# Second expert stage: the 1/std and the shift applied by VectorE to the down product, with W2 centred beforehand

## The edit

The normalising pass over the hidden rows, (h - mu)/std, is gone. The mean is taken out by centring W2 once: each W2 column, multiplied by g1, loses its mean over the 512 hidden units. TensorE works on the ReLU output itself, and VectorE multiplies the down product by 1/std and adds the shift row; a ReLU by ScalarE follows. The one-row shift matmul is gone. The shift and the column means come from a two-row matmul ahead of the stage, go through DRAM and come back on all 128 partitions. VectorE centres W2, in 32 passes during the attention of the first four pairs; GpSimd's 32 scaling passes are gone. The 1/std values have four buffers in place of two. Expert numbers are loaded into registers for four tiles at a time. ScalarE's order within a step changes. The diff, cut to its core:

```diff
@@ -90,8 +91,8 @@
         more = wreg[:, 0:NT * D].rearrange("p (n d) -> p n d", n=NT)
         rows1 = sb("rows1", [2 * E * HC, P])
         cols1 = sb("cols1", [P, 2 * E * HC])
-        g1_col = cols1[:, 0:E * HC]
-        be1_col = cols1[:, E * HC:]
+        g1_of = cols1[:, 0:E * HC].rearrange("p (e c) -> p c e", e=E)
+        fold_cols = cols1[:, :].rearrange("p (a k) -> p k a", a=2)
         wqkv0 = sb("wqkv0", [P, 3, P])
         raw1_all = sb("raw1_all", [P, 3 * PAIRS * P])
         raw1 = raw1_all[:, :].rearrange("p (n a c) -> p n a c", n=3, a=PAIRS)
...
-        shift_row = raw1_all[0:1, 2 * E * D:].rearrange("p (e d) -> p e d", e=E)
+        shift_rep = raw1_all[:, 2 * E * D:].rearrange("p (e d) -> p e d", e=E)
         wo_w = sb("wo_w", [P, PAIRS, D])
...
@@ -657,20 +661,17 @@
             nc.tensor.matmul(bank[par][:, :], xsT[:, par, :], of_expert(up_w), start=True, stop=True).then_inc(M0.u, 1)
 
         def pe_hidden(pe, m, j, par):
-            pe.wait_ge(m.h, j + 1)
+            pe.wait_ge(m.h if m is M0 else m.relu, j + 1)
             pe.wait_ge(m.hte, j)
             for c in range(HC):
                 mm = nc.tensor.transpose(bank[4][:, bass.ts(c, P)], hh[:, par, bass.ts(c, P)], ident[:, :])
             mm.then_inc(m.ht, 1)
 
-        def pe_down(pe, m, j, par, weights, shift=None):
+        def pe_down(pe, m, j, par, weights):
             pe.wait_ge(m.hte, j + 1)
-            pe.wait_ge(m.ye if m is M0 else m.yr, j)
+            pe.wait_ge(m.ye if m is M0 else m.yz, j)
             for c in range(HC):
-                mm = nc.tensor.matmul(bank[5][:, 0:D], hT[:, par, c, :], weights(c), start=(c == 0),
-                                      stop=(c == HC - 1 and shift is None))
-            if shift is not None:
-                mm = nc.tensor.matmul(bank[5][:, 0:D], ones_f[:, :], shift, start=False, stop=True)
+                mm = nc.tensor.matmul(bank[5][:, 0:D], hT[:, par, c, :], weights(c), start=(c == 0), stop=(c == HC - 1))
             mm.then_inc(m.dn, 1)
 
         def pe_down0(pe, j, par, e):
...
@@ -859,13 +860,32 @@
 
 
         def run1(eng, step, first, stop):
-            j = loops(eng, step, first, ((4, TILES1 - 4, 4, True),))
-            while j < stop:
-                step(j, j % 2, None)
+
+            def of(j, k, i=None):
+                step(j, k % 2, k % 4, j // 4 if i is None else i)
+
+            j = first
+            while j < 4:
+                of(j, j)
                 j += 1
+            with eng.Fori(1, TILES1 // 4 - 1) as i:
+                for k in range(4):
+                    of(4 * i + k, k, i)
+            for j in range(TILES1 - 4, stop):
+                of(j, j)
 
         def ok1(j):
             return in_range(j, TILES1)
+
+        UP, OUT, BIAS = range(3)
+
+        def quads(eng, i, first):
+
+            loaded = nc.values_load_multi_w_load_instructions(
+                quads1[0:1, bass.ds(i, 1), first:first + 2, :].rearrange("p a w k -> p (a w k)"),
+                engines=[eng], min_val=0, max_val=E - 1,
+                skip_runtime_bounds_check_because=CLAMPED)[1]
+            return {first: loaded[0:4], first + 1: loaded[4:8]}
 
         def moe1_pe(pe):
             def rows(j, par):
...
+
+            held = {}
+
+            def step(j, s, q, i):
+
                 if ok1(j):
                     pe_hidden(pe, M1, j, s)
+                    if q == 0:
+                        held.update(quads(PE_ENGINE, i, UP))
+                    e_up, e_down = held[UP][q], held[OUT][q]
+                else:
+                    e_down = pe_expert(pe, expert1, j - 1, E - 1) if ok1(j - 1) else None
+                    e_up = pe_expert(pe, expert1, j + 3, E - 1) if ok1(j + 3) else None
                 if ok1(j + 4):
                     rows(j + 4, s)
                 if ok1(j - 1):
@@ -901,18 +926,21 @@
             run1(pe, step, -4, TILES1 + 1)
 
         def moe1_act(act):
-            def step(j, s, kind):
-                if not isinstance(j, int) or -1 <= j < TILES1 + 2:
-
-                    act.wait_ge(M1.var, j + 2)
-                    nc.scalar.activation(hsd[:, s, :], hmv[:, s, :, 1], ACT.Sqrt, bias=eps[:, :]).then_inc(M1.sd, 1)
+            def step(j, s, q, i):
                 if ok1(j):
                     act.wait_ge(M1.ht, j + 1)
                     if not isinstance(j, int) or j >= 2:
                         act.wait_ge(M1.dn, j - 1)
                     nc.scalar.activation(hT[:, s, :, :].rearrange("p c t -> p (c t)"), bank[4][:, :], ACT.Copy).then_inc(M1.hte, 1)
+                if not isinstance(j, int) or -1 <= j < TILES1 + 2:
+
+                    act.wait_ge(M1.var, j + 2)
+                    nc.scalar.activation(hsd[:, s, :], hmv[:, s, :, 1], ACT.Sqrt, bias=eps[:, :]).then_inc(M1.sd, 1)
                 if ok1(j + 2):
                     act.wait_ge(M1.add, j + 3)
+                    if not isinstance(j, int) or j >= 0:
+                        act.wait_ge(M1.ht, j + 1)
+                        act.wait_ge(M1.stat, j + 1)
                     nc.scalar.activation(hh[:, s, :], sg[:, s, :], ACT.Relu).then_inc(M1.relu, 1)
                 if ok1(j + 4):
                     act.wait_ge(M1.xt, j + 5)
...
@@ -920,24 +948,21 @@
                         act.wait_ge(M1.u, j + 3)
                     nc.scalar.activation(xsT[:, s, :], bank[6][:, 0:P], ACT.Copy).then_inc(M1.xe, 1)
                 if ok1(j - 1):
-                    act.wait_ge(M1.dn, j)
-                    if not isinstance(j, int) or j >= 3:
-                        act.wait_ge(M1.yg, j - 2)
-                    nc.scalar.activation(yb[:, 1 - s, :], bank[5][:, 0:D], ACT.Relu).then_inc(M1.yr, 1)
-                if ok1(j + 1):
-                    act.wait_ge(M1.sh, j + 2)
-                    v = hh[:, 1 - s, :]
-                    nc.scalar.activation(v, v, ACT.Identity, bias=hsh[:, s:s + 1], scale=hrs[:, s, 0:1]).then_inc(M1.h, 1)
+                    act.wait_ge(M1.yz, j)
+                    nc.scalar.activation(yb[:, 1 - s, :], yb[:, 1 - s, :], ACT.Relu).then_inc(M1.yr, 1)
             run1(act, step, -4, TILES1 + 2)
 
         def expert_of(eng, j):
             return eng.value_load(expert1[0:1, bass.ds(j, 1)], min_val=0, max_val=E - 1)
 
         def moe1_dve(dve):
-            def step(j, s, kind):
+            held = {}
+
+            def step(j, s, q, i):
                 h, y = ok1(j + 1), ok1(j - 2)
-
-                e = expert_of(dve, j + 2) if ok1(j + 2) else None
+                if not ok1(j):
+                    e = expert_of(dve, j + 2) if ok1(j + 2) else None
+                    e_out = expert_of(dve, j - 1) if ok1(j - 1) else None
                 if not isinstance(j, int) or -1 <= j < TILES1 + 2:
 
                     if h:
@@ -947,9 +972,13 @@
                         dve.wait_ge(M1.yr, j - 1)
                         i1 = nc.vector.bn_stats(hst[:, s, 1, :], yb[:, s, :])
                     i1.then_inc(M1.stat, 1)
+                    if ok1(j):
+                        if q == 0:
+                            held.update(quads(DVE_ENGINE, i, OUT))
+                        e, e_out = held[BIAS][q], held[OUT][q]
                     dve.wait_ge(M1.stat, j + 2)
                     if not isinstance(j, int) or j >= 4:
-                        dve.wait_ge(M1.yn, j - 3)
+                        dve.wait_ge(M1.ym, j - 3)
                     nc.vector.memset(turnstile[:, 2:3], 0.0)
                     if h:
                         i1 = nc.vector.bn_aggr(hmv[:, s, 0, :], hst[:, s, 0, :])
@@ -964,27 +993,37 @@
                                             ALU.add).then_inc(M1.add, 1)
                 if not isinstance(j, int) or -1 <= j < TILES1 + 2:
                     dve.wait_ge(M1.sd, j + 2)
-                    nc.vector.reciprocal(hrs[:, s, :], hsd[:, s, :]).then_inc(M1.rst, 1)
+                    nc.vector.reciprocal(hrs[:, q, :], hsd[:, s, :]).then_inc(M1.rst, 1)
                     dve.wait_ge(M1.rst, j + 2)
-                if h:
-                    nc.vector.scalar_tensor_tensor(hsh[:, s:s + 1], hmv[:, s, 0, 0:1], -1.0, hrs[:, s, 0:1], ALU.mult,
-                                                   ALU.mult).then_inc(M1.sh, 1)
+                if ok1(j - 1):
+                    dve.wait_ge(M1.dn, j)
+                    if not isinstance(j, int) or j >= 3:
+                        dve.wait_ge(M1.yg, j - 2)
+                    nc.vector.scalar_tensor_tensor(yb[:, 1 - s, :], bank[5][:, 0:D], hrs[:, (q + 2) % 4, 0:1],
+                                                   shift_rep[:, bass.ds(e_out, 1), :].rearrange("p a d -> p (a d)"),
+                                                   ALU.mult, ALU.add).then_inc(M1.yz, 1)
             link(dve, nc.vector.memset(hmv[:, :, :, :], 1.0))
             run1(dve, step, -3, TILES1 + 2)
 
         def moe1_pool(pool):
-            def step(j, s, kind):
-
-                e = expert_of(pool, j)
+            held = []
+
+            def step(j, s, q, i):
+
+                if q == 0:
```

(115 more changed lines are left out.)

## The computation

```python
def _layernorm(h, g, b):
    mu = h.mean(axis=-1, keepdims=True)
    var = ((h - mu) ** 2).mean(axis=-1, keepdims=True)
    return (h - mu) * jax.lax.rsqrt(var + EPS) * g[:, None, :] + b[:, None, :]
...
h = jnp.einsum('td,edf->etf', xt, W1) + b1[:, None, :]
h = _layernorm(jax.nn.relu(h), g1, be1)
y = jnp.einsum('etf,efd->etd', h, W2) + b2[:, None, :]
y = _layernorm(jax.nn.relu(y), g2, be2)
```

## The kernel as it stood

| | value |
|---|---|
| time, median of 3 runs | 722.83 us (721.95 to 724.39) |
| time of the profiled execution | 723.69 us |
| its span in the profile | 721.8 us |
| TensorE busy | 671.6 us (93%) |
| VectorE busy | 503.7 us (70%) |
| ScalarE busy | 440.8 us (61%) |
| GpSimd busy | 207.3 us (29%) |
| share of the chain that ended last | PE 71%, DVE 10%, issue 7%, ACT 6%, POOL 3% |

### One profiled run, no edit

One profiled execution on the slowest core, in us unless ns is written; L12 is line 12 of the kernel. 1 busy time (PEld: TensorE's weight loads), 2 busy tenths in 40 slices (PEclk: granted clock), 3 DMA queues, 4 the chain that ended last, 5 costly groups with the idle time before them and its releaser, 6 DMA issues.

```text
span 721.8 us, 16636 instructions
## 1 busy us (share of the span) xinstructions
PE 671.6 (93%) x4556; PEld 433.6 (60%) x4557; DVE 503.7 (70%) x1859; ACT 440.8 (61%) x1173; POOL 207.3 (29%) x349
## 2 busy tenths in 40 slices
PE   5999999996898999999998799999979999999996
PEld 2666777664465565656565466666656565656563
DVE  6664555477467988787878566666647888787885
ACT  4333434453555666676766687787757676766754
POOL 1062000283170057400000055555557781000000
PEclk9999999999899999999999999999999999999999
DMA  9971111117400001100000011111101100000011
GB/s 300 279 225 40 41 45 40 30 42 244 172 1 0 2 34 53 41 0 0 0 0 0 26 45 40 40 44 40 30 26 53 52 12 0 0 0 0 1 30 30
DMA packets 47566, 37.18 MB, mean 52 GB/s; under 512 B 4833, under 2 KB 41505, under 8 KB 47394
## 3 DMA queue, kind: packets, MB, share of 16 engines
q1 hardware_dynamic: 44018, 30.14, 13.9%
q0 software_dynamic: 3072, 6.30, 2.9%
q10 hardware_dynamic: 432, 0.20, 0.1%
HBM read 24.30 MB, written 12.32 MB: 51 GB/s over the span
## 4 chain that ended last, share of the span: by engine, by line
PE 71%; DVE 10%; issue 7%; ACT 6%; POOL 3%; DMA 2%; DVEq 0%; ACTq 0%; SPq 0%; POOLq 0%
PE bank L441 9%; PE bank L670 8%; PE bank L391 7%; PE bank L345 7%; PE bank L404 6%; PE bank L663 5%; PE bank L880 4%; PE bank L364 4%; PE bank L454 3%; DVE prT L419 3%; PE bank L657 3%; PE bank L673 2%; PE bank L655 2%; ACT pr L511 2%; PE bank L687 2%
## 5 line engine op out<-in xcount | busy, mean ns | idle before, releaser
L511 ACT ACTIVATE pr<-sm,nmax 128x128 f32<-128x128 f32 (+3 forms) x272 | 150.0, 553 | 122.4 <-DVE nmax L566 121.9
L566 DVE CUSTOM_DVE_ANT_0 sm<-bank,maskw 128x128 f32<-128x128 f32 (+3 forms) x272 | 122.5, 487 | 13.8 <-issue 10.7
L404 PE MATMUL bank<-ident,pr 128*128 128x128 f32 x680 | 109.4, 286 | 16.3 <-DVE prT L419 7.1
L404 PEld LDWEIGHTS bank<-ident,pr 128*128 128x128 f32 x680 | 74.4, 142 | 61.8 <-DVE nmax L566 34.3
L577 DVE TENSOR_SCALAR pr<-pr,rinv 128x128 f32<-128x128 f32 (+3 forms) x272 | 99.8, 407 | 5.1
L391 PE MATMUL bank<-kT,qT 64*64 64x128 f32 (+3 forms) x1024 | 100.1, 462 | 0.0
L441 PE MATMUL bank<-prT,vv 128*64 128x128 f32 (+3 forms) x512 | 76.0, 439 | 0.0
L670 PE MATMUL bank<-wreg,hT 128*128 x496 | 66.1, 276 | 1.1 <-ACT ys L811 0.6
L441 PEld LDWEIGHTS bank<-prT,vv 128*64 128x64 f32 x512 | 35.4, 136 | 51.3 <-issue 46.7
L670 PEld LDWEIGHTS bank<-wreg,hT 128*128 128x128 f32 x496 | 60.2, 192 | 1.7 <-issue 1.5
L981 POOL TENSOR_TENSOR yb<-yb,hmv 128x128 f32<-128x128 f32 x40 | 16.0, 401 | 148.7 <-DVE hrs L967 148.6
(11 more groups left out here) (199 smaller groups left out, 1162.0 us busy)
## 6 DMA issues: line engine op xcount, KB each, us to landing
xs<-sorted SPq DMA_DIRECT2D x62, 64.0 KB, 1.7
made<-ys SPq DMA_DIRECT2D x62, 64.0 KB, 1.5
sorted<-zeros SPq DMA_DIRECT2D x1, 2560.0 KB, 16.2
wreg<-in_L_ffn_W_dram SPq DMA_DIRECT2D x1, 2048.0 KB, 10.4
wreg<-in_L_ffn_b_dram SPq DMA_DIRECT2D x1, 2048.0 KB, 14.9
wreg<-in_L_ffn_w_gate_dram SPq DMA_DIRECT2D x1, 1792.0 KB, 8.8
wreg<-in_L_ffn_w_up_dram SPq DMA_DIRECT2D x1, 1792.0 KB, 13.2
wreg<-in_L_ffn_w_down_dram SPq DMA_DIRECT2D x7, 256.0 KB, 7.5
```

What stands on the lines that cost most here:

```text
L404: mm = nc.tensor.transpose(bank[4 + g % 2][:, at:at + P], pr[:, par, h, q_off(qt) + kt * P:q_off(qt) + (kt + 1) * P], ident[:, :])
L511: nc.scalar.activation(pr[:, par, h, q_off(qt):q_off(qt) + n], sm[:, qt % 2, h, 0:n], ACT.Exp, bias=nmax[:, par, c:c + 1], scale=-1.0, acc ...
L566: nc.vector.tensor_tensor_reduce(sm[:, qt % 2, h, 0:n], scores_at(qt, h), maskw[:, T - n:T], A.scale, 3e38, ALU.add, ALU.min, nmax[:, par, ...
```

## Measured

The edit saved 3.0% of the run time.

| | before | after |
|---|---|---|
| time, median of 4 runs | 722.54 us (721.95 to 724.39) | 701.14 us (699.3 to 701.41) |
| ratio | | 0.9698, 95% interval 0.9674 to 0.9722 |
| span of the profiled execution | 721.8 us | 699.3 us |

The kernel got 3.0% faster. The profiled executions can be cut at the first output projection of the second attention, and at the first and the last bias add of the expert stage (line 963 before, line 992 after).

A forecast was written before the change was run, and what follows sets the result against it. The prediction took TensorE's work and the wait for ScalarE's normalising pass to bound the second expert stage. From 722.8 us it took 17 us off there and added 3 us elsewhere: 709 us, range 702 to 717.

The forecast's parts named there:

- the term "+ 3": Outside the second expert stage: 2 us for VectorE's centring passes in attention plus 1 us waiting for GpSimd's last rows.
- TensorE gives up 0.42 us a tile for the shift matmul: Second expert stage: removing the one-row shift matmul, from 511.77 to the up matmul at 512.19, frees 0.42 us per tile.
- 2.70 us a tile, 17 us in all: Second expert stage: each of 40 tiles falls from about 3.13 to 2.70 us, 0.43 us less, 17 us in total.
- Two things close the loop: Second expert stage: nearly full TensorE and transposes waiting for ScalarE's 0.80 us normalising pass set the 3.13 us tile.
- VectorE has some 2.2 us of work, under 2.70: Second expert stage: VectorE's 2.02 us per tile plus the new 282 ns scale-and-shift work still fits under 2.70 us.
- the way to the slower side: Second expert stage: VectorE's statistics chain with register loads becomes a 3.1 us loop, centring paid fully: 731 us; slower 0.06.
- TensorE busy 17.64 of 18.00 us, so almost nothing to give back: Second expert stage: TensorE's busy reading before the change leaves it almost no time of its own to give back.
- Centring 2 us, 1 us for VectorE's wait for GpSimd's last rows: Attention, outside the stage: 32 centring passes, 9 us of work mostly hidden behind TensorE, cost 2 us; the wait costs 1 us.

## Review

### Why the prediction was wrong

The main cause of the measured 21 us is the expert stage, 18.4 us over 39 steps, 3.13 to 2.66 us a tile. In the kernel before, TensorE's work and ScalarE's normalising pass held the tile together: the pass was on the chain in one turn of four, and in the others its lateness stretched TensorE's transposes from 0.44 to 0.66 us. Close behind stood a third limit, VectorE's stream with a register load in each step, and the change moved all three at once. Shown by parts: in the kernel before, the shift matmul left out alone gave 7.1 us in the stage, the normalising pass left out alone 8.0 us, both together only 8.3 us, and in all three the full pipeline then kept 3.00 us a tile. The kernel after, with only VectorE's loads put back, two in each step one by one, took 741.39 us. That it was the loads that lifted the third limit rests on this run and on the chain; the kernel before with both parts left out and its loads taken four tiles at a time was not run, and ScalarE's new order and the four buffers of 1/std were not tried alone.

- *"709 us, range 702 to 717", faster.* Measured 701.14 us: the direction held, the time lies below the range. The step that failed is the term "+ 3" outside the stage (2 us for centring, 1 us for a wait of VectorE). In its place the profiles show -4.1 us (-3.2 ahead of the first output projection, +1.2 from there to the stage, -2.1 behind it). That is 7 of the 8 us missed; the stage, with 18.4 for 17 us, is the rest. The two costs in the term were about right; savings outside the stage were put at nothing without a reason, and they are larger (the last point of this list).
- *TensorE gives up 0.42 us a tile for the shift matmul.* Right: put back into the kernel after, it takes 0.41 us of TensorE's chain.
- *2.70 us a tile, 17 us in all.* Measured 2.66 us and 18.4 us, but for another reason. I took 2.70 for what TensorE needs; by estimate it needs 2.49 us (2.90 with the shift matmul put back, less 0.41), as the transposes then start under the up matmul. The 2.66 us is VectorE's and ScalarE's: bias add, ReLU, statistics, 2.60 us, with 2.97 each fourth tile for the loads. That the two come out alike is luck. The step of 3.13 us that I started from was also one of the shorter ones of its round of four, which is 3.20 us on average.
- *Two things close the loop.* There was a third right behind. With the shift matmul and the normalising pass both removed the kernel still took 711.95 us, 2.92 us a tile, held by VectorE's stream.
- *VectorE has some 2.2 us of work, under 2.70.* The sum is nearly right: 15.11 us busy in 18 is 2.23 us a tile, though the new pass takes 350 ns and not 282 (and ScalarE came to 1.8 us a tile, not 1.7). The inference from it is not, since busy time leaves out the register loads. With one load a step, VectorE's stream took 2.92 us at about 2.0 us busy. I named register loads only for the way to the slower side. That way was real (3.61 us a tile) and the change had closed it by taking four tiles' numbers in one load (0.60 us) placed behind the statistics, where it costs about 0.37 us in four tiles. The Trainium skill, "Perfetto Trace Analysis", section "Sequencer Loop", says that a sequencer pushes engine instructions into a queue and executes control instructions itself; these traces agree, with 1.1 us of VectorE idle behind two loads.
- *TensorE busy 17.64 of 18.00 us, so almost nothing to give back.* The same reading stands in the kernel after (39.23 of 40), where TensorE has slack. The profile's ends of matmuls are modelled, and a slack as small as this doesn't show in them; the chain told the limit. A larger one does show: with the shift matmul and the pass both left out TensorE reads 34.83 of 40. The Trainium skill, "Perfetto Trace Analysis", section "Identifying the Most-Contended Engine", says that matmul busy share is no good measure of how close TensorE is to its roofline, the peak rate; 39.25 against 39.23 us agrees.
- *Centring 2 us, 1 us for VectorE's wait for GpSimd's last rows.* Both about right: 1.6 us in the stretch ahead of the stage by leaving the passes out, out of 9.6 us of VectorE's time (32 of about 346 ns). The wait shows in the trace: from the first matmul of the next attention to the first masking pass it is 4.8 us before and 5.8 us after.
- *What I left out.* Behind the stage, the pipeline drains faster, without the pass, the shift and the wait for them in each last tile: from the last bias add to the next attention's first matmul 10.5 us before, 7.8 us after. Ahead of it, the products that make the shift (line 1425 before, line 1466 after) lost eight one-row products with b2, one for each expert. At full clock two experts took 2.5 us from start to start and take 1.8 us. But in one of the four groups of two this gains nothing, as TensorE then waits 0.94 us for VectorE: from one turning of the input rows to the next (lines 1052 and 1091) it is 4.03 us in both forms. The next two groups went from 4.82 to 4.04 and from 4.14 to 3.44 us (the kernel before without the normalising pass against the kernel after without centring, both at a granted clock of 1.00 there). With the first that is about 2.2 us by estimate. The first output projection comes 3.9 us earlier on average in the four kernels of the new form than in the four of the old; the rest goes along with the granted clock (see below), and why the clock differs stays open.

### What to carry to other kernels

When a tile is held by a loop, list every loop whose length is near it, those of an engine's instruction stream with its register loads included, before pricing what is removed: taking one away gives only the distance to the next, and here a second removal gave almost nothing (8.3 us in the stage for the shift matmul and the pass together, 8.0 for the pass alone). Busy shares of VectorE don't contain its register loads, and a busy share of TensorE of 98% can contain some slack; the chain of waits shows both. Loads of indices for a dynamic loop are worth taking for several turns at once, away from the place where the engine would wait for them; here two loads put back into each step cost 37 us in the stage. And one step of a loop is not its mean: read as many steps as the loop has turns in its body.

### What the runs showed of the hardware

- One expert number loaded to a register on VectorE takes 0.30 us, and 0.19 us of arithmetic follow. Eight numbers in one load take 0.60 us. The first line is of the kernel after with loads per step, the second of the kernel after; durations are min/median/max in ns.

```profile
L956 DVEq TENSOR_LOAD <-expert x80: 298/307/559, 392.8 to 541.9; - x80
```

```profile
L884 DVEq TENSOR_LOAD <-quads x10: 596/600/630, 402.6 to 498.8; - x10
```

- TensorE waits about 3.5 us for the loads of W2 and b2 ahead of the products that make the shift, in both kernels, and from 176 to 200 us the granted clock averages 0.79 before and 0.93 after; it was 1.00 in two variants of the kernel after, the one without centring and the one with VectorE's loads in each step. The first output projection started at 218.9, 218.2, 216.3 and 215.5 us in the four kernels of the old form, whose clocks from 176 to 200 us were 0.79, 0.79, 0.93 and 0.86, and at 215.7, 212.3, 212.5 and 212.7 us in the four of the new, with 0.93, 0.93, 1.00 and 1.00. The first two of these differ in the next 12 us: 0.72 and 1.00. The eight such products of one expert (of the kernel before) took 1.87 us where the granted clock was 0.50, its lower level (1.2 GHz), and 1.03 us where it was 1.00 (2.4 GHz).
